# Attention: output products over two groups, gate and residual on GpSimd, gate by tanh

**Profile.** How to read it: one execution, slowest core, us unless ns; L and a number is a source line. 1 busy time by engine, 2 the same in 40 slices (tenths; PEclk the granted TensorE clock), 3 DMA queues, 4 the chain that set the end, 5 groups by cost and what they waited for, 6 DMA issues and landing times.

```text
span 4131.8 us, 76085 instructions
## 1 busy us (share of the span) xinstructions
PE 3560.6 (86%) x22400; PEld 1862.3 (45%) x22400; DVE 2489.0 (60%) x5285; ACT 1908.7 (46%) x3808; POOL 1612.0 (39%) x1991
## 2 busy tenths in 40 slices
PE   8999999945545989899898988989899898988987
PEld 5555555533332444444444444444444444444443
DVE  3443444421215777677777776777677776776774
ACT  2223333311111656564565655556555565655555
POOL 1111111136744444353454444545344443544531
PEclk9999999967766999999999999999999999999998
DMA  3222222246642232232223222232231322322221
GB/s 112 92 91 86 91 91 91 81 132 154 147 91 74 53 87 64 61 77 57 75 56 81 71 61 76 55 80 71 59 78 46 85 58 69 76 58 75 54 72 41
DMA packets 273904, 323.35 MB, mean 78 GB/s; under 512 B 81520, under 2 KB 198000, under 8 KB 273280
## 3 DMA queue, kind: packets, MB, share of 16 engines
q1 hardware_dynamic: 214112, 219.98, 19.1%
q0 software_dynamic: 54816, 81.91, 8.8%
q10 hardware_dynamic: 4608, 16.78, 1.0%
HBM read 115.44 MB, written 83.92 MB: 48 GB/s over the span
## 4 chain that ended last, share of the span: by engine, by line
PE 42%; SPq 11%; DVE 6%; issue 5%; ACT 5%; DMA 1%; POOL 0%; DVEq 0%; ACTq 0%; POOLq 0%
PE ps_o L1379 11%; PE ps_m L1343 10%; PE ps_s L1366 8%; SPq L958 5%; SPq L960 5%; PE ps_x L1317 4%; PE ps_x L1393 4%; ACT probs L1151 3%; PE ps_x L1331 2%; DVE mx L1206 2%; PE ps_m L1346 2%; PE ps_s L1369 2%; DVE s_d L1248 1%; DMA ks<-part 1%; SPq L945 1%
## 5 line engine op out<-in xcount | busy, mean ns | idle before, releaser
L1206 DVE TENSOR_REDUCE mx<-ps_m 128x1 f32<-128x512 f32 (+4 forms) x2496 | 1499.8, 643 | 708.7 <-PE ps_m L1346 457.6
L1151 ACT ACTIVATE probs<-ps_s 128x512 f32<-128x512 f32 (+2 forms) x2496 | 1224.0, 568 | 780.7 <-PE ps_s L1369 582.2
L1343 PE MATMUL ps_m<-ks,qs 96*128 96x512 bf16 (+3 forms) x3072 | 899.3, 338 | 44.3 <-DVE mx L1206 35.2
L1366 PE MATMUL ps_s<-qs,ks 99*128 99x512 bf16 (+3 forms) x3072 | 801.2, 330 | 125.5 <-ACT probs L1151 51.9
L1379 PE MATMUL ps_o<-probs,v 128*32 128x512 f32 (+3 forms) x6144 | 659.9, 502 | 0.5 <-ACT o_sum L1118 0.4
L1343 PEld LDWEIGHTS ps_m<-ks,qs 96*128 96x128 bf16 x3072 | 292.0, 99 | 702.1 <-DVE mx L1206 450.1
L1366 PEld LDWEIGHTS ps_s<-qs,ks 99*128 99x128 bf16 x3072 | 297.5, 98 | 438.3 <-ACT probs L1151 232.0
L388 PE MATMUL ps_gu<-xnT,w_gu 128*128 128x512 f32 x1024 | 453.8, 599 | 10.9 <-DVE act L314 10.9
L1346 PE MATMUL ps_m<-mask_qk,ident_bf 128*128 128x128 bf16 x2048 | 408.2, 224 | 0.0
L1369 PE MATMUL ps_s<-mask_kq,ident_bf 128*128 128x128 bf16 x2048 | 394.6, 221 | 0.0
L1033 POOL TENSOR_TENSOR part<-rs,part 128x512 bf16<-128x512 f32 x128 | 149.8, 1171 | 556.3 <-ACT part L1103 552.3
(11 more groups left out here) (111 smaller groups left out, 3890.6 us busy)
## 6 DMA issues: line engine op xcount, KB each, us to landing
qs<-part SPq DMA_DIRECT2D x1280, 32.0 KB, 2.0
ks<-part SPq DMA_DIRECT2D x1280, 32.0 KB, 2.0
x_t<-in_L_attn_x_dram SPq DMA_DIRECT2D x32, 512.0 KB, 4.2
table_dram<-xn SPq DMA_DIRECT2D x32, 512.0 KB, 3.0
xnT_dram<-xnT ACTq DMA_DIRECT2D x32, 512.0 KB, 2.8
y_dram<-y_t POOLq DMA_DIRECT2D x32, 512.0 KB, 3.4
e_w_gu<-fn_expert_gate_up_w_dram SPq DMA_DIRECT2D x64, 256.0 KB, 2.9
xT<-xnT_dram SPq DMA_DIRECT2D x32, 512.0 KB, 3.9
```

What stands on the lines that cost most here:

```text
L1151: act.activation(probs[:, u % 2, h:h + n, 0:w], ps_s[:, e % NBUF, 0:n * w].rearrange("p (h w) -> p h w", h=n), ACT.Exp, scale=HD ** -0.5). ...
L1206: dve.tensor_reduce(mx[:, kh, h:h + n, qt], ps_m[:, c % NBUF, 0:n * w].rearrange("p (h w) -> p h w", h=n), AX_X, ALU.max).then_inc(mx_done ...
L1343: last = pe.matmul(ps_m[:, c % NBUF, k * w:(k + 1) * w], qs[g][0:NT, h0 + k, qt * P:(qt + 1) * P], ks[g][0:NT, h0 + k, kh * HALF:kh * HALF ...
L1366: last = pe.matmul(ps_s[:, buf, k * w:(k + 1) * w], ks[g][0:NT + NPART, h0 + k, kt * P:(kt + 1) * P], qs[g][0:NT + NPART, h0 + k, q0:q0 + ...
```

**Old kernel.**

| | us |
|---|---|
| median of 3 runs | 4133.23 (4126.35 to 4145.73) |
| profiled execution: own time | 4133.78 |
| profiled execution: span | 4131.8 |
| TensorE busy over the span | 3560.6 (86%) |
| VectorE busy | 2489.0 (60%) |
| ScalarE busy | 1908.7 (46%) |
| GpSimd busy | 1612.0 (39%) |

**Task.**

```python
# x: (16, 1024, 256) float32; 16 heads of 16
xn = layernorm(x)
qkv = (xn @ w_qkv).reshape(B, S, 3, 16, 16)
Q, K, V = rope(qkv[:, :, 0]), rope(qkv[:, :, 1]), qkv[:, :, 2]
attn = softmax(causal(einsum('bqhd,bkhd->bhqk', Q, K) * 16 ** -0.5))
s = einsum('bhqk,bkhd->bqhd', attn, V).reshape(B, S, 256) @ w_proj + b_proj
g = silu(ffn(xn))          # shared expert + top 8 of 64 experts
out = x + s * g
```

**Change tried.** The four output products of a batch move from units 5 to 8 of group 0 to unit 8 of group 0 and units 3, 5 and 8 of group 1. VectorE keeps one step of each, out of PSUM: 0.5 * product + 0.5 * bias. The gate is written as silu(y) = 0.5 * y * (1 + tanh(y / 2)): ScalarE computes the tanh, two in unit 1 and two in unit 2 of group 0, and GpSimd does the other four passes (+1, times y, times the product, plus x). GpSimd's body is reordered for it: the heads of group 0 are moved in group 1. The number of max pieces in each unit is found by another rule, one piece at a time to the unit that it lengthens least, by estimated lengths of three engines.

```diff
-D_UNIT = {5: 0, 6: 1, 7: 2, 8: 3}
+OUT_AT = {(0, 8): 0, (1, 3): 1, (1, 5): 2, (1, 8): 3}
+GATE_AT = {(0, 1): (0, 1), (0, 2): (2, 3)}
...
-        def unit_time(g, u):
-            exps = sum(440 + 2 * n * width(u) for _, n in SCORES[u])
-            return max(exps, sum(pieces_of_unit(*has(False, False, g), u)) + 2200)
+        def fixed_work(g, u):
+            project, project_values, _ = has(False, False, g)
+            pe = sum(pieces_of_unit(g, *has(False, False, g), u)) + 300
+            act = sum(440 + 2 * n * width(u) for _, n in SCORES[u])
+            act += 1450 * ((u in (0, 4)) + project * (u in (0, 2, 5, 6, 8, 9)) + (project_values and u in V_UNIT) + len(GATE_AT.get((g, u), ())))
+            dve = 5300 * (u in (1, 6)) + 1800 * (u in (0, 2)) + 3100 * (u == LAST_MAX) + 1700 * ((g, u) in OUT_AT)
+            return pe, act, dve
         def shares(g):
             slots = [((g - 2) % NG, u) for u in range(LAST_MAX + 1, NU)] + [((g - 1) % NG, u) for u in range(LAST_MAX + 1)]
-            times = [unit_time(*slot) for slot in slots]
-            ends = [round(NCH * sum(times[:i + 1]) / sum(times)) for i in range(NU)]
+            counts = [0] * NU
+            def length(i, n):
+                pe, act, dve = fixed_work(*slots[i])
+                return max(pe + 600 * n, act, dve + 1400 * n)
+            for _ in range(NCH):
+                i = min(range(NU), key=lambda i: (length(i, counts[i] + 1) - length(i, counts[i]),
+                                                  length(i, counts[i] + 1) / max(length(i, 0), 1)))
+                counts[i] += 1
+            ends = list(itertools.accumulate(counts))
...
             # GpSimd
+                def gate_up(b, j):
...
+                    pool.tensor_scalar(gate[:, j], gate[:, j], 1.0, None, ALU.add).then_inc(raised, 1)
...
+                    pool.tensor_tensor(gate[:, j], gate[:, j], y_d[:, j], ALU.mult).then_inc(opened, 1)
+                def finish(b, j):
...
+                    pool.tensor_tensor(gate[:, j], gate[:, j], s_d[:, j % 2], ALU.mult).then_inc(gated, 1)
+                    pool.wait_ge(out_sent[j % 2], (b * 2 + j // 2) * 16 + 16)
...
+                    pool.tensor_tensor(out_d[:, j % 2], gate[:, j], x_d[:, j], ALU.add).then_inc(out_done, 1)
...
                 def body(b, first, last):
                     for g in range(NG):
...
+                        if project:
+                            rope(tq, 0)
                         if g == 0 and not first:
                             move_heads(NG - 1, q - 1, 1)
-                        if not (last and g >= NG - AHEAD):
-                            tb, tg, tq = target(b, g, AHEAD)
-                            rope_split(tg, tq)
-                        if g > 0:
+                        if project:
+                            rope(tq, 1)
+                        if g == 1:
+                            if not first:
+                                pool.wait_ge(pr_ps, b * 4 - 2)
+                            move_heads(0, q - 1, 0)
+                        if g >= 2:
                             move_heads(g - 1, q - 1, 1)
-                        if g == 0 and not first:
-                            pool.wait_ge(pr_ps, b * 4)
-                        move_heads(g, q, 0)
+                        if gating and g == 0:
+                            for j in range(4):
+                                gate_up(b - 1, j)
+                        if project:
+                            rest(tg, tq, 0)
+                            rest(tg, tq, 1)
+                        if gating and g == 1:
+                            finish(b - 1, 1)
+                        if g >= 1:
+                            move_heads(g, q, 0)
+                        if project:
+                            low(tg, tq, 0)
+                            low(tg, tq, 1)
+                            stack(tg, tq)
+                        if gating:
+                            if g == 1:
+                                finish(b - 1, 2)
+                            finish(b - 1, 0 if g == 0 else 3)
+                        if g == 1:
+                            if not first:
+                                pool.wait_ge(pr_ps, b * 4)
+                            move_heads(0, q - 1, 1)
...
             # ScalarE
-                        act.activation(gate[:, j], y_d[:, j], ACT.Silu).then_inc(gate_done, 1)
+                    act.activation(gate[:, j], y_d[:, j], ACT.Tanh, scale=0.5).then_inc(gate_done, 1)
...
             # VectorE
-                def finish(b, j):
+                def project_out(b, j):
                     k = b * 4 + j
...
-                    dve.tensor_tensor(s_d[:, j % 2], ps_x[:, :].rearrange("p (t d) -> p t d", t=2),
-                                      bias[:, :, :].to_broadcast([P, 2, D]), ALU.add).then_inc(pr_done, 1)
...
-                    dve.tensor_tensor(s_d[:, j % 2], s_d[:, j % 2], gate[:, j], ALU.mult).then_inc(gated, 1)
...
-                    dve.tensor_tensor(out_d[:, j % 2], s_d[:, j % 2], x_d[:, j], ALU.add).then_inc(out_done, 1)
+                    dve.scalar_tensor_tensor(out=s_d[:, j % 2], in0=ps_x[:, :].rearrange("p (t d) -> p t d", t=2), scalar=0.5,
+                                             in1=bias[:, :, :].to_broadcast([P, 2, D]),
+                                             op0=ALU.mult, op1=ALU.add).then_inc(pr_done, 1)
```

More of the change, by code:

```diff
@@ L1 @@
+import itertools
 from contextlib import ExitStack
@@ L844, in attention @@
         pr_ps, pr_done, gate_done = sem("pr_ps"), sem("pr_done"), sem("gate_done")
-        gated, out_done = sem("gated"), sem("out_done")
+        raised = sem("raised")
+        bias_half, opened, gated, out_done = sem("bias_half"), sem("opened"), sem("gated"), sem("out_done")
         out_sent = [sem("out_sent0"), sem("out_sent1")]
@@ L860, in has, with pieces_of_unit @@
         def has(b_first, b_last, g):
-            return (not (b_last and g >= NG - AHEAD), g == 0 or g == 2 and not b_last, g == 0 and not b_first)
-        def pieces_of_unit(project, project_values, gating, u):
+            return (not (b_last and g >= NG - AHEAD), g == 0 or g == 2 and not b_last, g < 2 and not b_first)
+        def pieces_of_unit(g, project, project_values, gating, u):
             pieces = [n * (width(u) + diagonal(u) * P) for _, n in SCORES[u]]
@@ L868, in pieces_of_unit @@
             pieces += [8 * 2 * P] * (QT // 2 * (project_values and u in V_UNIT))
-            pieces += [16 * D] * (gating and u in D_UNIT)
+            pieces += [16 * D] * (gating and (g, u) in OUT_AT)
             pieces += [4 * width(max(u - 1, 0)) + 300]
             return pieces
-        def unit_time(g, u):
-            exps = sum(440 + 2 * n * width(u) for _, n in SCORES[u])
-            return max(exps, sum(pieces_of_unit(*has(False, False, g), u)) + 2200)
+        def fixed_work(g, u):
[5 more added lines that the diff above has]
+            return pe, act, dve
         def shares(g):
             slots = [((g - 2) % NG, u) for u in range(LAST_MAX + 1, NU)] + [((g - 1) % NG, u) for u in range(LAST_MAX + 1)]
-            times = [unit_time(*slot) for slot in slots]
-            ends = [round(NCH * sum(times[:i + 1]) / sum(times)) for i in range(NU)]
-            return {u: (end - n, end) for (_, u), end, n in zip(slots, ends, [e2 - e1 for e1, e2 in zip([0] + ends, ends)])}
+            counts = [0] * NU
[7 more added lines that the diff above has]
+            ends = list(itertools.accumulate(counts))
+            return {u: (end - n, end) for (_, u), end, n in zip(slots, ends, counts)}
         MAX_AT = [shares(g) for g in range(NG)]
@@ L965, in send @@
                     sp.dma_start(out[bass.ds(b * S + j * 2 * P, 2 * P)].rearrange("(t p) d -> p t d", p=P),
-                                   out_d[:, j % 2]).then_inc(out_sent[j % 2], 16)
+                                 out_d[:, j % 2]).then_inc(out_sent[j % 2], 16)
+                for j in range(2):
+                    sp.sem_inc(out_sent[j], 16)
                 for q in range(AHEAD):
@@ L987, in body @@
                                 sp.dma_start(y_d[:, j], y_dram[tok].rearrange("(t p) d -> p t d", p=P)).then_inc(xd_in[j], 16)
-                        if g == 0 and not first:
-                            for j in range(4):
-                                send(b - 1, j)
                         if not (last and g == NG - 1):
@@ L995, in body @@
                             stack(tg, tq)
+                        if not first:
+                            for (at, _), j in OUT_AT.items():
+                                if at == g:
+                                    send(b - 1, j)
                 per_batch(sp, body)
@@ L999, in _ @@
                 for j in range(2):
-                    sp.wait_ge(out_sent[j], 16 * 2 * B)
+                    sp.wait_ge(out_sent[j], 16 * 2 * B + 16)
             @block.gpsimd
@@ L1004, in _, with rope @@
                 pool.wait_ge(rope_in, 32)
-                def rope_split(g, q):
```

(151 more changed lines are left out.)

**Forecast.** The prediction took TensorE to set the pace in the attention stage; 4133 us before, less 80 of its idle time, plus 8 at the end, gave 4061 us, 8 times in 10 within 3985 to 4125.

**Effect.** The edit cost 4.0% of the run time.

The changed kernel took 4304.05 us (median of 4 runs, 4290.32 to 4309.31) against 4131.97 before: ratio 1.0404, 95% interval 1.0376 to 1.0433, so 4% slower. The profiled execution took 4290.32 us, its span is 4288.6. TensorE's busy total hardly moved (3564.5 us against 3560.6); what grew is its idle time.

What follows compares the result with a forecast made beforehand.

Steps and rivals of the forecast that it cites:

- TensorE sets the pace, and group 0 held 7.8 idle us: Attention stage: TensorE busy 159.67 of a batch's 174.8 us; the group with the output products lasts 57.80, 7.8 idle.
- The table loads vanish if tanh shares exp's table, and with them a gap of 6.9 us between exps: ScalarE's gates: silu and exp table loads take 2.56 of 6.9 us between exps; TensorE's scores wait 2.16 us for it.
- 5 to 6 us a batch gained, 80 us: Group with the output products: 5 to 6 of TensorE's 7.8 idle us go, 5.3 x 15 batches = 80 us.
- GpSimd takes over four passes, some 20 us a batch, mostly off the path: GpSimd: added passes of 1.27 us each fit its idle 37.5 and 16.2 us of two groups, mostly off the path.
- The end costs 8 us: End of the kernel: nothing hides GpSimd's added passes there, so 8 us are charged.
- The strongest way to the other side: Group 0's head moves wait on GpSimd, VectorE stalls on `o_norm`, max pieces starve TensorE: 4170 us; slower at all 0.11.

**Why the prediction was wrong.**

The main cause of the 4% loss is one store queued behind other work. SyncE sends output tile 1 after the 40 stacking DMAs of group 1 (copies of parts of q and k for a coming group), 34 us after the tile is complete (2503.2 to 2537.07), 26.3 of them these DMAs. GpSimd needs that tile's buffer for tile 3, stands 20.9 us, and moves the heads of group 0 late; VectorE stands 20 us on `o_norm`, the tile that those heads are moved from, with all its row maxima behind it, and TensorE 18 us. GpSimd's wait comes once in each of 15 batches (289.6 us over the whole trace). With that store alone put ahead of the stacking (the early send), the kernel took 4012.61 us, 291 less than as changed, and 2.8% less than before (ratio 0.9718, 0.9702 to 0.9735).

- *TensorE sets the pace, and group 0 held 7.8 idle us.* Right: group 0 fell from 57.80 to 43.4 us, its idle time to 2.2, though some of its products and max pieces only moved on to other groups (groups 0 and 1 together fell from 93.90 to 85.1 us).
- *The table loads vanish if tanh shares exp's table, and with them a gap of 6.9 us between exps.* Right: 32 loads in the attention became one. The 6.9 us were counted from the start of the last exps; from their end (2554.22) to the next ones (2559.51) it is 5.3. The Trainium skill, "ScalarE: Activation LUTs", section "Table sets: the hidden batching unit", lists tanh in the set anchored by exp; the trace agrees. With silu replaced by a bare tanh in the kernel before (the factor y / 2 and the +1 left out), 56 us went, 3.8 a batch; the prediction had read one wait of 2.16 us from the trace for it.
- *5 to 6 us a batch gained, 80 us.* Mis-sized, on the low side. Without the stall the whole change gains 115 us against the 4128.08 of before in that comparison, 7.7 a batch, after paying for its longer end; the prediction had 72 us with the end paid. Of these, 67 us depend on the new spread of max pieces, which the prediction had left at nothing: with the old spread and the early send TensorE waited 63.8 us for row maxima in twelve batches, with the new one 4.4. With the old spread the rest of the change gains 48.5 us, no more than tanh alone did. The wait for VectorE to read the products out of `ps_x` did shrink there, from 58.5 to 12.9 us in twelve batches, but the wait for row maxima grew from 27.0 to 63.8, so the shorter path out of `ps_x` showed no gain of its own. What it is worth alone, and what the new spread is worth without it, no run shows.
- *GpSimd takes over four passes, some 20 us a batch, mostly off the path.* This is the step that failed: the work was taken to be off the path because GpSimd had idle time. Its size was right: GpSimd is busy 20.7 us a batch more (100.88 against 80.20), and with the early send this load costs no stall. But room was read from idle time, by engine, and not from the order of waits within one engine: the last pass of tile 3 waits for the store of tile 1, 20.9 us a batch, and behind it in GpSimd's program stand the move of the heads and the next rotary embedding. So the passes came onto TensorE's path, at 18 us a batch. The prediction didn't follow SyncE's order to that store, which the diff had put behind the stacking.
- *The end costs 8 us.* Right: from the last transpose of the heads (start) to the end 25.2 us before, 32.4 after, 7.2 more.
- *The strongest way to the other side: head moves late, VectorE stalled on `o_norm`, the new spread starving TensorE, 6 us a batch, 4170 us.* The wait was named, but held for a queue of GpSimd's own work and priced, with the spread, at a third of its 20 us; and the spread helped, so that it wasn't on that side. With the heads moved before tile 3 is finished and the late store left, the kernel took 4163.98 us: 140 us came back with the wait on `o_norm`, and of the 151 us that stayed most came through ScalarE, which waited 9.1 us a batch for the late rotary embedding.

**What to carry to other kernels.**

When work moves to an engine with idle time, follow each of its waits to the instruction that will release it, and then to what stands ahead of that instruction in its own engine's order: here a finished tile lay 34 us, 26 of them behind 40 other DMA issues. A store that frees a buffer goes ahead of a long run of issues that free nothing. A stalled kernel can hide a good change: look at the groups that the change was for (43.4 us in place of 57.80, and with the group that took its products 85.1 in place of 93.90) before it is undone.

**What was not expected of the hardware.**

SyncE's stacking DMAs start 0.63 us apart, with a few longer steps, so the run of 40 issues alone is 26.3 us long (2510.52 to 2536.8), though the DMA engines are busy for only 0.22 and 0.19 of the two groups (1 and 2) that it lies in.

Small VectorE steps got longer where a pass of GpSimd ran beside them. The combining of two maxima (group by line, 1900 to 4100 us), first in the kernel before with tanh alone, as in the kernel before itself, then in the changed one:

```profile
L1212 DVE TENSOR_TENSOR mx<-mx 128x16 f32<-128x16 f32 x50 | 8.8, 176 | 1.7
```

```profile
L1298 DVE TENSOR_TENSOR mx<-mx 128x16 f32<-128x16 f32 x46 | 27.2, 591 | 1.6
```

The mean goes from 176 to 591 ns for the same operation and shape, and hides two kinds: over the whole trace the median stays at 175 ns, and the longest takes 1174. One of the long ones, and the pass of GpSimd that it met:

```profile
2689.57 1.17 DVE L1298 TENSOR_TENSOR mx<-mx 128x16 f32<-128x16 f32 x1
2689.43 1.27 POOL L1091 TENSOR_TENSOR out_d<-gate,x_d 128x512 f32<-128x512 f32 x1 [0.17 <-issue]
```

VectorE's step began 0.14 us after the pass began and ended 0.04 us after it ended. The Trainium skill, "SBUF — State Buffer", section "Who interferes with whom", says that a VectorE instruction with two SBUF inputs contends with a GpSimd instruction that reads SBUF, that the shared port pair is an exclusive lock, and that the order of issue decides who blocks. The trace agrees with it here (the later of the two lasted until the other was over; GpSimd's added passes take 1.26 to 1.50 us each), but no run isolated it, and what it cost the kernel is not shown.
